# A four-stage network over eight images, its interleaved image loop re-cut and ordered by a table per engine

### Which function is being tuned?

```python
x = x + window_attention(_ln_c(x))   # per 8x8 window: softmax(q k^T / sqrt(128)) v, then wo; 16 windows of 64 pixels
t = to_tokens(x)
t = t + nibble_adder(_ln_t(t))       # see below
x = from_tokens(t)
x = x + channel_gate(_ln_c(x)) * _ln_c(x)   # mean over pixels, offsets, bilinear sampling, sigmoid
t = to_tokens(x)
t = t + moe(_ln_t(t))                # 8 experts, top 2 with capacity 1280, gelu, 128 -> 512 -> 128

def nibble_adder(x):                 # x: 8 x 1024 x 128
    # x_ge (8 positions x 40): nibbles decoded by argmax(x[16] > 0.5), two opcode columns
    y_add = pipeline(x_ge, Wa, ba)   # three 40x40 layers, relu after the first two
    y_sub = pipeline(x_ge, Ws, bs)
    y = where(m_add, y_add, where(m_sub, y_sub, x_ge))
    # only positions 0 and 1, and columns 25 and the last one, are used:
    out = x; out[32:48] += 2 * onehot(res_lo) * active; out[36:52] += 2 * onehot(res_hi) * active
    out[40] += carry
    return out
```

### Which lines change?

Attention is split in two parts, `front` (turning the image, its norm, turning the normed tiles) and `attend` (query to the addition), with two buffers for the normed transpose. The nibble stage is split in `nibble` (norm and decoding) and `adder` (the three layers and the answer), with two buffers for its masks. One order table per engine replaces the common list.

In attention the row maximum is subtracted by VectorE and one exponential covers the image; the row sums are a VectorE reduction, and the division moves behind the product with v, into the addition to T. The probabilities are turned as sixteen 64x64 blocks instead of eight 128x128 ones, and the product with v is made in sixteen blocks too.

In the adder the second layer writes the two positions to the two halves of one bank; the third layer takes both at once, for both weight sets, and VectorE picks the result with the mask. The normed rows are made twice: 64 columns by VectorE for decoding, and the whole row with T added by ScalarE in place (scale 1 + rstd), so that the answer adds only its columns.

The loads of images 1, 2 and 3 are each issued one place earlier in the queue: image 1 before the adder's weights, image 3 before the clearing of `pair`. The diff, cut:

```diff
 
 
-STEPS = [
-    ("nibble", "last", 1), ("dispatch", "norm", 0), ("attend", "exp", 2), ("dispatch", "power", 0),
-    ("scatter", "second", -1),
-    ("attend", "probs", 2), ("nibble", "answer", 1), ("attend", "turn_p", 2), ("window", "copy", 3),
-    ("gate", "norm", 1), ("dispatch", "scale", 0), ("attend", "pv", 2), ("attend", "turn_x", 3),
...
+ORDER = {
+    "tensor": """
+        front.turn_x.0 front.turn_xn.0 attend.query.0 attend.v0.0 attend.scores.0 attend.v1.0 front.turn_x.1
...
+    "vector": """
...
+        nibble.decode.4 gate.value.3 attend.v0.5 gate.sigmoid.3 dispatch.slots.2 gate.add.3 attend.v1.5 attend.shift.5
+        dispatch.norm.3 adder.answer.4 front.norm.6 gate.norm.4 attend.probs.5 attend.add.5 nibble.norm.5
+        dispatch.top2.3 nibble.decode.5 gate.offsets.4 dispatch.slots.3 gate.value.4 gate.sigmoid.4 attend.v0.6
+        gate.add.4 dispatch.norm.4 attend.v1.6 attend.shift.6 front.norm.7 adder.answer.5 gate.norm.5 attend.probs.6
+        attend.add.6 nibble.norm.6 dispatch.top2.4 nibble.decode.6 gate.offsets.5 dispatch.slots.4 gate.value.5
...
+    "gpsimd": """
+        front.power.0 front.power.1 nibble.power.0 gate.power.0 front.power.2 nibble.power.1 dispatch.power.0
+        gate.power.1 front.power.3 nibble.power.2 dispatch.power.1 front.power.4 gate.power.2 nibble.power.3
+        scatter.first.0 scatter.second.0 dispatch.power.2 gate.power.3 front.power.5 nibble.power.4 scatter.first.1
+        scatter.second.1 dispatch.power.3 gate.power.4 front.power.6 nibble.power.5 scatter.first.2 scatter.second.2
+        dispatch.power.4 gate.power.5 front.power.7 nibble.power.6 scatter.first.3 scatter.second.3 dispatch.power.5
+        nibble.power.7 gate.power.6 scatter.first.4 scatter.second.4 dispatch.power.6 gate.power.7 scatter.first.5
+        scatter.second.5 dispatch.power.7 scatter.first.6 scatter.second.6 scatter.first.7 scatter.second.7""",
+}
 
...
 
 
-def image_loop(walk):
-    for i in range(-DEPTH, B + 1):
-        for stage, step, ahead in STEPS:
-            if 0 <= i + ahead < B:
-                walk(stage, step, i + ahead)
+def image_order(engine, walk):
+
+    for entry in ORDER[engine].split():
+        stage, step, image = entry.split(".")
+        walk(stage, step, int(image))
 
 
 def first_apart(eng, n, body):
...
+        res_ps = md[0][:, 0:8 * TI].rearrange("p (j m o) -> p j m o", j=TI, m=2)
...
-                (w2n[2 * GE + m:2 * GE + m + 1, cols], A[bias][1:2, :]),
-                (w3n[m * GE:(m + 1) * GE, :], A[wt][2]),
-                (w3n[2 * GE + m:2 * GE + m + 1, :], A[bias][2:3, :]),
+                (w2n[m * GE:(m + 1) * GE, 0:GE], A[wt][1]),
+                (w2n[2 * GE + m:2 * GE + m + 1, 0:GE], A[bias][1:2, :]),
             ]
+            for at in (0, HALF_ROWS):
+                block_loads += [
+                    (w3n[at:at + GE, m, :], A[wt][2]),
+                    (w3n[at + GE + m:at + GE + m + 1, m, :], A[bias][2:3, :]),
+                ]
 
         @block.sync
...
+            load_image(1)
 
             sp.wait_ge(s["blocks_zeroed"], 1)
             for dst, src in block_loads:
                 sp.dma_start(dst, src).then_inc(s["weights_in"], 16)
-            load_image(1)
+            load_image(2)
 
             sp.wait_ge(s["emptied"], 1)
             for e in range(E):
                 sp.dma_start(slots_v[e], empty[:]).then_inc(s["slots_empty"], 16)
-            load_image(2)
+            load_image(3)
             sp.wait_ge(s["zeroed"], 1)
             for k in range(KTOP):
                 for b in range(B):
                     sp.dma_start(pair_v[k, :, b * TI:(b + 1) * TI, :], zero[:].rearrange("p (t c) -> p t c", c=P)
                                  ).then_inc(s["cleared"], 16)
-            with sp.Fori(3, B) as b:
+            for b in range(4, B):
                 load_image(b)
             for par in range(2):
                 load_experts(par, par)
...
+                    used(pool, "t2_base", b)
                     power(bvar, brs, bnm, bsh, "n", b + 1)
+                    pool.tensor_scalar(brs1[:], brs[:], 1.0, None, ALU.add).then_inc(s["base_n"], 1)
                 elif (stage, step) == ("gate", "power"):
                     power(rvar, rrs, rnm, rsh, "r", b + 1)
                 elif (stage, step) == ("dispatch", "power"):
...
-                elif step == "query":
+                        act.activation(half(xnTs[b % 2], h), fa[h][:], ACT.Copy).then_inc(s["xnT_saved"], 1)
+
+            def attend(step, b):
+                if step == "query":
                     used(act, "scores_done", b)
                     if isinstance(b, int) and b == 0:
...
                     act.wait_ge(s["shifted"], b + 1)
-                    for j in range(TI):
-                        last = act.activation(s_sb[:, j, :], fb[0][:, j * WT:(j + 1) * WT], ACT.Exp, scale=SCALE,
-                                              bias=nmax[:, j:j + 1], accum_out=ssum[:, j:j + 1])
-                    last.then_inc(s["exp_done"], 1)
+                    act.activation(s_sb[:], s_raw[:], ACT.Exp, scale=SCALE).then_inc(s["exp_done"], 1)
                 elif step == "turn_p":
                     used(act, "av_done", 2 * b)
-                    for h in range(2):
-                        act.wait_ge(s["p_turned"], 2 * b + h + 1)
-                        act.activation(half(pT, h), fa[h][:], ACT.Copy).then_inc(s["pT_saved"], 1)
+                    act.wait_ge(s["p_turned"], b + 1)
+                    act.activation(pT_win, fb[1][:].rearrange("p (j q) -> p j q", q=WT), ACT.Copy
+                                   ).then_inc(s["pT_saved"], 1)
 
...
-                if step == "scale":
-                    used(act, "t2_added", b)
-                    wait_alone(act, "shift_n", b + 1)
+                if step == "base":
+
+                    act.wait_ge(s["base_n"], b + 1)
+                    act.wait_ge(s["yn_ready"], b + 1)
                     for j in range(TI):
-                        last = scaled(yn[:, j, :], b, brs, bsh, j)
-                    last.then_inc(s["yn_ready"], 1)
-                elif step == "turn_f":
+                        last = scaled(T[:, b * TI + j, :], b, brs1, bsh, j)
+                    last.then_inc(s["t2_base"], 1)
+
+            def adder(step, b):
+                if step == "turn_f":
                     for h in range(2):
                         act.wait_ge(s["feat_turned"], 2 * b + h + 1)
                         act.activation(half(featT, h), md[h][0:PARTS * GROUP, :], ACT.Copy).then_inc(s["featT_saved"], 1)
-                elif step in ("hidden1", "hidden2"):
-                    if step == "hidden2":
-                        used(act, "res_done", b)
+                elif step == "hidden1":
                     for n in range(4):
-                        act.wait_ge(s["layer_done"], 8 * b + 4 * (step == "hidden2") + n + 1)
-                        act.activation((h1, h2)[step == "hidden2"][:, n, :], md[n % 2][0:HID, :], ACT.Relu
-                                       ).then_inc(s["relu_done"], 1)
+                        act.wait_ge(s["layer_done"], 6 * b + n + 1)
+                        act.activation(h1[:, n, :], md[n % 2][0:HID, :], ACT.Relu).then_inc(s["relu_done"], 1)
+                elif step == "hidden2":
+                    used(act, "res_done", b)
+                    for h in range(2):
+                        act.wait_ge(s["layer_done"], 6 * b + 4 + h + 1)
...
-                elif step == "query":
-                    used(pe, "t1_added", 2 * b)
-                    for h in range(2):
+
+            def attend(step, b):
+                xnT = xnTs[b % 2]
+                if step == "query":
+                    for h in range(2):
+                        used(pe, "t1_added", 2 * (b - 1) + h + 1)
...
+                elif step in ("v0", "v1"):
+                    h = int(step == "v1")
+                    if h == 0:
+                        pe.wait_ge(s["q_saved"], 2 * b + 1)
+                    else:
+                        pe.wait_ge(s["v_saved"], 2 * b + 1)
+                    for t in range(HT):
+                        j = h * HT + t
+                        last = pe.matmul(fb[0][:, t * P:(t + 1) * P], xnT[:, j * P:(j + 1) * P], wov[:],
+                                         start=True, stop=True)
+                    last.then_inc(s["v_done"], 1)
...
                 elif step == "turn_p":
-                    pe.wait_ge(s["probs_ready"], b + 1)
-                    for h in range(2):
-                        pe.wait_ge(s["v_saved"], 2 * b + h + 1)
-                        turn(fa[h], lambda t: probs[:, h * HT + t, :], "p_turned")
+                    pe.wait_ge(s["exp_done"], b + 1)
+                    for j in range(TI):
+                        for w in range(2):
+                            own = slice(w * WT, (w + 1) * WT)
+                            last = pe.matmul(fb[1][own, j * WT:(j + 1) * WT], s_sb[own, j, :], ident[own, own],
```

(118 more changed lines are left out.)

136 lines of the change are left out of this document (94 added, 42 removed).

### What did one profiled run look like?

How to read it: one execution, slowest core, us unless ns; L and a number is a source line. 1 busy time by engine, 2 the same in 40 slices (tenths; PEclk the granted TensorE clock), 3 DMA queues, 4 the chain that set the end, 5 groups by cost and what they waited for, 6 DMA issues and landing times.

```text
span 627.3 us, 8826 instructions
## 1 busy us (share of the span) xinstructions
PE 442.9 (71%) x2612; PEld 340.2 (54%) x2612; DVE 331.9 (53%) x1350; ACT 302.2 (48%) x754; POOL 284.6 (45%) x308
## 2 busy tenths in 40 slices
PE   3637769798696885967956831206999999999063
PEld 3424656657565574555742721203878777878053
DVE  3344658978687787796867353301332323332174
ACT  4435586965867777668643332102333434343033
POOL 6010121358377474683745737370444466445400
PEclk9867768887687877977765555556999999999655
DMA  3079700112011031110000000003133332120397
GB/s 90 3 265 405 313 1 1 34 36 70 6 39 60 26 96 51 35 36 12 24 10 7 6 2 11 3 1 112 43 111 112 110 119 76 72 64 39 136 398 298
DMA packets 23587, 52.29 MB, mean 83 GB/s; under 512 B 6482, under 2 KB 11684, under 8 KB 23545
## 3 DMA queue, kind: packets, MB, share of 16 engines
q1 hardware_dynamic: 15736, 36.91, 16.7%
q0 software_dynamic: 6656, 10.69, 4.9%
q10 hardware_dynamic: 1152, 4.19, 1.6%
HBM read 23.11 MB, written 31.88 MB: 88 GB/s over the span
## 4 chain that ended last, share of the span: by engine, by line
PE 37%; ACT 17%; DVE 12%; POOL 12%; issue 9%; DMA 6%; SPq 5%; POOLq 0%; ACTq 0%; DVEq 0%
POOL slots L446 7%; PE fb L847 6%; PE misc L858 5%; PE md L847 5%; PE gx L858 5%; SPq L370 4%; PE fb L720 4%; ACT y L545 3%; ACT yn L545 3%; ACT xn L545 3%; DMA out<-xfT 3%; PE md L771 3%; PE md L776 2%; ACT h L602 2%; POOL rrs L437 2%
## 5 line engine op out<-in xcount | busy, mean ns | idle before, releaser
L446 POOL DMA_INDIRECT slots<-xr,slot x128 | 136.9, 1069 | 111.6 <-DVE slot L1112 63.7
L517 POOL DMA_INDIRECT pair<-yo,dest x80 | 78.7, 984 | 85.7 <-DVE yo L1151 64.7
L651 ACT ACTIVATE he<-fb,b1c 128x512 f32<-128x512 f32 (+1 forms) x48 | 29.2, 616 | 111.8 <-PE fb L847 111.8
L787 PE MATMUL misc<-y,mean_w 128*128 128x128 f32 x128 | 29.3, 422 | 32.3 <-ACT y L545 32.3
L699 PE MATMUL fa<-ident,xn 128*128 128x128 f32 x96 | 20.3, 359 | 41.5 <-ACT xn L545 19.8
L602 ACT ACTIVATE h<-md 82x512 f32<-82x512 f32 x64 | 36.1, 589 | 26.7 <-PE md L771 26.6
L787 PEld LDWEIGHTS misc<-y,mean_w 128*128 128x128 f32 x128 | 27.4, 326 | 33.2 <-ACT y L545 33.2
L776 PEld LDWEIGHTS md<-w3n,h 82*128 82x128 f32 x256 | 36.0, 227 | 13.2 <-ACT h L602 13.2
L776 PE MATMUL md<-w3n,h 82*128 82x2 f32 x256 | 36.7, 278 | 5.5 <-ACT h L602 5.5
L858 PEld LDWEIGHTS gx<-w,he 128*128 128x128 f32 x320 | 37.6, 192 | 4.0 <-issue 3.6
L858 PEld LDWEIGHTS misc<-w,he 128*128 128x128 f32 x320 | 37.5, 192 | 3.6 <-issue 3.1
(11 more groups left out here) (217 smaller groups left out, 997.2 us busy)
## 6 DMA issues: line engine op xcount, KB each, us to landing
pair<-zero SPq DMA_DIRECT2D x16, 512.0 KB, 9.9
slots<-empty SPq DMA_DIRECT2D x8, 660.0 KB, 8.0
g<-slots SPq DMA_DIRECT2D x8, 660.0 KB, 5.3
xin<-in_x SPq DMA_DIRECT2D x8, 512.0 KB, 3.6
w<-in_w SPq DMA_DIRECT2D x16, 256.0 KB, 3.1
slots<-xr,slot POOLq DMA_INDIRECT x128, 2.3
out<-xin ACTq DMA_DIRECT2D x4, 512.0 KB, 4.8
out<-xfT ACTq DMA_DIRECT2D x4, 512.0 KB, 5.0
```

Of the source, the lines that this page charges most:

```text
L446: pool.indirect_dma_start(out=slots_d.ap(), out_offset=bass.IndirectOffsetOnAxis(ap=slot[b % 2][:, k, j:j + 1], axis=0), in_=xr[b % 2][:, ...
L517: pool.indirect_dma_start(out=pair_d.ap(), out_offset=bass.IndirectOffsetOnAxis(ap=dest[par][:, t:t + 1], axis=0), in_=yo[par][:, t, :], i ...
L651: act.activation(he[q % 2][:, f, 0:n], first_ps[f][:, 0:n], ACT.Gelu, bias=b1c[:, bass.ds((2 * i + par) * FC + f, 1)]).then_inc(s["gelu_do ...
L787: last = pe.matmul(yrow_ps, mean_w[:], y[:, j, :], start=(j == 0), stop=(j == TI - 1))
```

### How fast was the old version?

| | |
|---|---|
| Time, median of 3 (lowest to highest) | 629.99 us (628.79 to 631.02) |
| The profiled execution's own time | 629.11 us |
| Its span | 627.3 us |
| PE busy (matmul) | 442.9 us, 71% |
| DVE busy | 331.9 us, 53% |
| ACT busy | 302.2 us, 48% |
| POOL busy | 284.6 us, 45% |
| Mean granted TensorE clock | 0.77 |
| Experts begin on the chain (g loaded) | 429.6 us |

### Faster or slower?

Faster: a run takes 5.6% less time than it did.

The changed kernel took 592.98 us (median of 5, 585.31 to 594.27) against 628.79 us before (median of 5, 624.13 to 631.02); the ratio is 0.944, 95% interval 0.938 to 0.951. Measured again on another chip it took 593.13 us, against 623.34 us, ratio 0.949 (0.943 to 0.955). The profiled execution is the fastest of the first five, 585.31 us with a span of 583.5 us; the other four took 592.75 to 594.27 us. A second profile, of the unedited changed kernel in the experiments, has a span of 589.7 us. Three chips were used, on which the kernel before took 628.8, 623.3 and 627.1 us, so kernels from different chips are best compared by their ratio to before.

A forecast was written before the change was run, and what follows sets the result against it. The prediction took the engines' shared order, no engine by itself, to bound the loop, with VectorE the bound afterwards. From 630 us it took 35 for the loop and 15 for the ramp: 580 us, range 560 to 602.

The forecast's parts named there:

- the order of the steps: In the image loop: engines wait for each other across one shared list, 41.0 us per image with TensorE busiest at 33.0.
- GpSimd's scatters in the circle: On GpSimd in the loop: sixteen scatters, about 22 us an image, lie among the mutual waits, with the norms' powers queued behind.
- The period: Between gate additions in the loop: about 36 us, from VectorE's 33.5 us of work and some 2.5 us of waits.
- 1 to 2 us more work for VectorE: In the loop: small additions, picking, the 64-column norm and subtraction add 1 to 2 us net, giving 33.5 us an image.
- some 5 us less for ScalarE: In the loop: fewer exponentials and second-layer relus, and the single probabilities copy, save some 5 us an image.
- VectorE as the bound: In the new loop: VectorE, at 33.5 us of work an image, becomes what bounds it.
- the lighter arithmetic: In attention and adder: modest savings, some 5 us an image on ScalarE and eight of sixteen last-layer products on TensorE.
- The ramp: Before the first gate addition: image 1 loaded ahead of the adder's weights and stages staggered from the start save 15 us.
- The tail: After the last gate addition: the last image's scatters, like the experts and last pass, stay as they are.
- The sum: Whole kernel: 630 us less 35 in the loop and 15 before it gives 580 us.
- The loop term: In the loop: 5 us an image over the seven later images saves 35 us.
- The way to the other side: In the loop: powers wait for scatter blocks while VectorE stands; 42 us or more an image, about 637 us; slower chance 0.04.

### Why was the prediction right, and where its steps missed?

**The main cause is the order of the steps, and it was named.** The prediction read a period of 41.0 us in which no engine was busy more than 33 us, and concluded that the order bounds the loop. That the order is needed for the gain is shown. With everything else of the change kept but one common list for all engines, the kernel took 626.9 us, ratio to before 1.001 (0.998 to 1.004), or 636.1 us with one step placed worse; with a table per engine it takes 593.1 us, ratio 0.949. The amount of VectorE's work is the same either way: 100.7 us in three periods of 126.9 us with the list, 101.4 us in 109.1 us with the tables. The tables do not take work away, they take away VectorE's idle time. The reverse, the tables with all of the old arithmetic, was not run, so it is not shown that the order alone would give the gain. The Trainium skill, "PSUM — Partial Sum Buffer", section "Engine vs sequencer instructions", states that the queues of ScalarE, VectorE and GpSimd are strict FIFO; the trace agrees: with the image loads put back to their old places, TensorE had ended image 0's query product at 20.6 us, and ScalarE read it at 41.9 us, behind the windowing of image 1, for whose load ScalarE stood 22.6 us.

**GpSimd's scatters in the circle.** The prediction said that an image's sixteen scatters of about 22 us stand in the circle with the powers queued behind them. On the chain of waits before, eight of the sixteen stood in the circle, 13.6 us from one power's start to the next. What the scatters cost is shown from both sides. Eight scatters ahead of the gate norm's power instead of behind the nibble norm's cost 20.2 us (619.3 against 599.0 us) with the other tables untouched, and taking the scatters behind the powers in the common list gave 9.6 us (626.9 to 617.3 us). They are not all of it: the best common list tried is at 0.985 of before and the tables at 0.949, and which engine's table does the rest was not tried apart.

**The period.** Forecast about 36 us for VectorE's 33.5 us of work with 2.5 us of waits; measured 36.0 us between two gate additions in the middle of the loop where it was 41.0, and a mean of 35.1 us over all seven periods where it was 40.0. In three middle periods of 36.4 us VectorE has 33.8 us of work and 2.6 us of idle time an image, where it had 32.0 and 9.0 us in the 41.0 us before:

```profile
178.30:301.30 123.00, 95.66 (x610) 73.03 (x609) 95.98 (x447) 85.81 (x235) 75.23 (x73) 0.79 0.14 44
```

The forecast of 1 to 2 us more work for VectorE was right: 1.7 us. The forecast of some 5 us less for ScalarE was too high: 3.5 us (302.2 to 274.1 us over eight images). Added one by one, eight exponentials of 311 ns and eight reads of 206 ns are 4.1 us, but they overlap: for image 0 they ran from 24.43 to 26.90 us, 2.5 us. No term of the sum hung on it.

**VectorE as the bound: too simple.** The prediction called VectorE the bound of the new loop. If its own work alone set the period, less of it would shorten it. With the eight exponentials put back, VectorE had 1.3 us an image less to do in the middle of the loop and the kernel took 603.8 us, 10.7 us more; the mean period went from 35.1 to 37.5 us. So VectorE, busy 93% of the time, is not the only bound. The edit also gave ScalarE 1.8 us more busy time an image (288.4 against 274.0 us over the eight) in a step that TensorE and then VectorE wait for, and the granted clock in the middle of the loop was 0.72 instead of 0.78; which of the two made how much of the 2.4 us is open. Under the tables the lighter exponential is thus worth up to 10.7 us, while under a common list all the lighter arithmetic together, with the earlier loads, gave nothing. The prediction took the lighter arithmetic as modest and gave it no term.

**The ramp.** Forecast 15 us, measured 14.7 us in the fastest execution, which was profiled, and 10.3 us in a second profile of the same kernel, whose span is 589.7 us; the other executions took 592 to 594 us, nearer to the second. That the load of image 1 matters is shown: with the loads put back the kernel took 615.8 us. But these 22.6 us are more than the whole gain of the ramp: ScalarE's table windows image 1 ahead of image 0's query, so under the tables a late load stops image 0 right at its start. Before, image 0's query was made at 19.2 us and its attention was through at 34.8 us, ahead of the load; the late load held image 0 only in its nibble stage, whose features were turned behind the norm and query of image 1 on the chain of waits. The early loads are a condition of the tables as much as a gain of their own.

**The tail: missed.** This step of the prediction failed: it left the last image's scatters as they are, a term of nothing. From the last gate addition to the landing of the first slots it takes 55.6 us instead of 50.2. GpSimd carries the late scatters into it: the last dispatch norm's power starts 5.9 us after the last gate addition instead of 3.9, directly behind the block of scatters, and 31.5 us instead of 28.2 pass from the last slot numbers to the landing, as the scatters of the image before are still under way. 2.0 + 3.3 makes the 5.4 us but for 0.1 us.

**The sum.** 630 - 35 - 15 = 580 us; with the measured terms it is 627.3 - 33.9 - 10.3 + 5.4 + 1.2 = 589.7 us, the span of the second profile. The loop term was right to 1 us; the tail's 5.4 us, a ramp 4.7 us smaller and 1.2 us in the experts and last pass make up most of the difference. All of them went the same way, so no error hid another. The way to the other side, in which each power waits for its block of scatters and the period grows to 42 us, did not come about. In the second profile only the dispatch norm's power stands behind the block, and for little: in two rounds in the middle of the loop it started 0.4 us (203.71 against 203.31) and 2.0 us (239.45 against 237.46) after VectorE had written its variance. The other three powers come after it, with no scatters ahead of them. With eight scatters moved ahead of the gate's power the wait was seen, at a mean period of 39.7 us.

### What carries over to other kernels?

When every engine of an interleaved loop has slack and the period is longer than any engine's work, follow the chain from one event to the same event of the next round: what stands in it only by queue order can be moved. Here the kernel with lighter arithmetic and a common list gained nothing, and with a table per engine on top it gained 5%. Long issue work on GpSimd belongs behind the short results that others wait for, at the price of a longer tail (5.4 us here), and a load must be ahead of the first in-order step that any queue places before urgent work. Once one engine is about 93% busy, do not count on it alone as the bound: take a little off it at another engine's cost, and look whether the period really falls, at a like clock.

### What was not expected of the hardware?

The same program had two ramps, by the granted clock of TensorE. In the stretch from 50 to 62 us it was 0.93 of full speed in an execution of 585.3 us and 0.50 in one of 591.5 us, with the engine busy 9.2 and 11.6 of 12 us; at 0.50 the adder's second layer took 3.68 us, at the higher clock 1.94 us. By the first gate addition the slower execution was 4.4 us behind, of 6.2 us between the two spans. The Trainium skill, "TensorE: Matmul & The Clock Gate", section "What's actually happening", states that a clock gate lets TensorE run at either 1.2 or 2.4 GHz; the 0.50 of the one profile is the lower level, and the 0.93 of the other a mean that lies near the upper. Before 50 us the two timelines differ by up to 0.8 us, with the later slower execution ahead; from 42 to 50 us TensorE was busy 3.6 and 3.7 of 8 us, and the clock was 0.66 and 0.50. What tipped it is open. A median over several executions is needed beside a profile here: the fastest one is 8 us below the median.
